# Column sums moved to the first stage, row sums to TensorE, and a tile's back end to the next period

### What does this kernel compute?

```python
# layer 0: attention on 4x4 block means, upsampled and batch-normalised
g   = group_norm(x)                              # 32 channels a group
xr  = g.reshape(b, c, 16, 4, 16, 4).mean((3, 5))
q, k, v = split(einsum('bchw,oc->bohw', xr, w_qkv))      # 8 heads of 32
out = softmax(l2norm(q) @ l2norm(k).T * temperature) @ v
x   = x + batch_norm(w_proj @ bilinear_64x64(out))
# layer 1: on groups of 32 channels, gx = group_norm(x)
xh, xw = gx.mean(3), gx.mean(2)                  # row and column means
gated  = gx * sigmoid(w1 @ xh + b1) * sigmoid(w1 @ xw + b1)
x1     = instance_norm(gated) * gamma + beta
x2     = w_pw @ depthwise3x3(gx) + biases
fmap   = resize(abs(rfft2(gx)).mean(-1)) * w_fp.sum(1) + b_fp
wts    = softmax(x1.mean) . x2 + softmax(x2.mean) . x1
x      = x + gx * sigmoid(wts + fmap)
```

### What does the change do?

Column sums of x + low are no longer folded by Pool in the tile stage. Pool folds x in the first stage, in place in its slot; VectorE's pooling reads the folded quarter; the sums go to memory. In the low stage TensorE computes the low part's column sums. In the tile stage VectorE adds the low part to x in place with a running sum, normalises into the other buffer by quarters, and no longer reduces rows: TensorE takes row sums from the row transform's zero frequency. The arguments, sigmoids and products of tile i run in the period of tile i+1, the added mean moves from ScalarE to VectorE, the frequency map's copy from VectorE to ScalarE, and two turns stand ahead of the group sum.

```diff
@@ Pool, first stage (new)
+            def fold1(b, s):
+                n = b * TPB + s
+                pool.wait_ge(xl[s % XR], 16 * (2 * b + s // XR + 1))
+                pool.wait_ge(scalar_squares.sem, scalar_squares.at(n, "sq"))
+                rows = xr[s % XR].rearrange("p (r a w) -> p r a w", r=PH, a=4)
+                pool.tensor_tensor(rows[:, :, 0:2], rows[:, :, 0:2], rows[:, :, 2:4], op=ALU.add).then_inc(pool_fold.done("twos"), 1)
...
+                pool.tensor_tensor(four.rearrange("p (r w) -> p r w", r=PH), rows[:, :, 0], rows[:, :, 1],
+                                   op=ALU.add).then_inc(pool_fold.done("fours"), 1)
...
+                pool.tensor_tensor(fold, four[:, 0:512], four[:, 512:1024], op=ALU.add).then_inc(pool_fold.done("c0"), 1)
...
+                pool.tensor_tensor(colx[:, s, :], fold[:, 0:64], fold[:, 64:128], op=ALU.add).then_inc(pool_fold.done("cols"), 1)
@@ VectorE, first stage
             def pool1(b, s):
-                dve.wait_ge(xl[s % XR], 16 * (2 * b + s // XR + 1))
+                dve.wait_ge(pool_fold.sem, pool_fold.at(b * TPB + s, "fours"))
...
-                dve.tensor_reduce(pooled[0][:, s, :].rearrange("p (r c) -> p r c", r=PH),
-                                  xr[s % XR].rearrange("p (r a c e) -> p r c a e", r=PH, a=4, c=PW),
-                                  axis=AX.XY, op=ALU.add).then_inc(vector_pool.done("pool"), 1)
+                dve.tensor_reduce(pooled[0][:, s, :], fours[s % 2].rearrange("p (l e) -> p l e", e=4),
+                                  axis=AX.X, op=ALU.add).then_inc(vector_pool.done("pool"), 1)
@@ TensorE, low stage
+                for k in range(2):
+                    pe.wait_ge(vector_low.sem, vector_low.at(b, f"add1{k}"))
+                    for t in range(TPB):
+                        ins = mm(bank[4][:, t * W:(t + 1) * W], ylow[k][:, t * P:(t + 1) * P], colup[:, k * W:(k + 1) * W],
+                                 start=(k == 0 and t == 0), stop=(k == 1 and t == TPB - 1))
+                    ins.then_inc(tensor_low.done(f"cu{k}"), 1)
@@ VectorE, low stage
+                    dve.wait_ge(tensor_low.sem, tensor_low.at(b, f"cu{k}"))
                     dve.tensor_tensor(ylow[k], ylow[k], part[k][0], op=ALU.subtract).then_inc(vector_low.done(f"rest{k}"), 1)
@@ TensorE, tile stage
+            def row_sums(i):
+                pe.wait_ge(scalar_spectrum.sem, scalar_spectrum.at(i, "b3"))
+                pe.wait_ge(scalar_gate.sem, scalar_gate.at(i, "exprow"))
+                for t in (E_COS, O_COS):
+                    for g in range(NG):
+                        ins = mm(bank[7][32 * g:32 * g + 32, 256:320], AH[:, :, t, 0], rsel[:, (2 * g + t) * 64:(2 * g + t + 1) * 64],
+                                 start=(t == E_COS), stop=(t == O_COS))
+                ins.then_inc(tensor_gate.done("rows"), 1)
...
             def period(i, u, n, new=True):
                 for k in range(4):
                     row_transform(i, k)
                     if new:
                         up(i + 1, 1 - u, k)
+                if back:
+                    arguments(i - 1, 0)
+                row_sums(i)
+                if back:
+                    arguments(i - 1, 1)
+                row_gate(i)
+                if new:
+                    stats(i + 1, 1 - u)
+                nyquist(i)
+                if back:
+                    arguments(i - 1, 2)
+                    arguments(i - 1, 3)
                 weight_map(i)
-                constant(i)
-                nyquist(i)
                 for k in range(4):
-                    column_transform(i, k, new)
-                    if new and k == 1:
-                        stats(i + 1, 1 - u)
+                    column_transform(i, k)
+                if new:
+                    turn_fill(i + 1, 1 - u, 0)
+                    turn_fill(i + 1, 1 - u, 1)
+                constant(i)
+                if new:
+                    column_gate(i + 1)
                 group_sum(i)
...
-                arguments(i, new)
@@ VectorE, tile stage
-                dve.tensor_reduce(RC[:, 0:64], X[u].rearrange("p (h w) -> p h w", h=64),
-                                  axis=AX.X, op=ALU.add).then_inc(vector_front.done("rows"), 1)
+                dve.scalar_tensor_tensor(XS[:, s], XS[:, s], 1.0, pair[0][:, :], op0=ALU.mult, op1=ALU.add,
+                                         accum_out=PAR[u][:, 16 + 2 * q:17 + 2 * q]).then_inc(vector_front.done(f"add{q}"), 1)
...
+            def add_mean(i, u, q):
+                dve.wait_ge(vector_back.sem, vector_back.at(i, f"mul{q}"))
+                r = ARG_ROWS[q]
+                dve.tensor_scalar(SIG[r], SIG[r], 0.5, MEAN, ALU.mult,
+                                  ALU.add).then_inc(vector_out.done(f"mean{q}"), 1)
```

More of the change, by code:

```diff
@@ L95, in constants @@
     c["up_gram"] = np.concatenate([kk[:P], kk[P:]], axis=1)
+    c["col_up"] = np.concatenate(np.split(np.einsum("q,wr->qrw", up.sum(axis=0), up).reshape(2 * P, 64), 2), axis=1)
     c["ident"] = np.eye(P)
@@ L99, in constants @@
     c["group_cols"] = np.tile(np.kron(np.eye(NG), np.ones((GC, 1))), (1, HH))
+    rsel = np.zeros((2, HH, 2, NG, 2, HH, 2))
+    for j in range(2):
+        for e in range(2):
+            for h in range(HH):
+                rsel[j, h, e, 2 * j + e, :, h, :] = np.array([[1, 1], [1, -1]]) / 16
+    c["row_sel"] = rsel.reshape(P, NG * 2 * 64)
     c["chan_sel"] = np.tile(np.eye(GC), (NG, 1))
     return {"c_" + n: np.ascontiguousarray(a, dtype=np.float32) for n, a in c.items()}
-ARG_PAIRS = [2, 0, 1, 2]
 ARG_ROWS = [0, 1, 3, 2]
@@ L223, in build @@
         junk1 = carve(PIX, BF16)
+        fours = [carve(PH * W) for _ in range(2)]
+        fold = carve(512)
+        colx = carve(TPB * W).rearrange("p (t w) -> p t w", t=TPB)
         at[0] = mark
@@ L233, in build @@
         ones = carve(P)
+        colu = carve(TPB * W)
         at[0] = 0
@@ L249, in build @@
         SIG = [carve(1024) for _ in range(4)]
-        TR = carve(2048)
         JUNK = carve(PIX, BF16)
         ROWS = carve(1024).rearrange("r (p x) -> r p x", p=2)
-        RC = carve(P)
-        CATS = [carve(P) for _ in range(2)]
+        CCL = carve(2 * W)
+        RC = carve(64)
+        RS = carve(64)
+        CS = carve(64)
+        MEAN = carve(1)
         FRL = carve(GC)
@@ L275, in build @@
         tensor_setup = steps("tensor_setup", ["argw", "p", "const"])
+        pool_fold = steps("pool_fold", ["twos", "fours", "c0", "c1", "c2", "cols"])
+        cx_stored = sem("column_sums_of_x_stored")
+        cu_stored = sem("column_sums_of_low_stored")
+        cols_landed = sem("column_sums_landed")
+        scalar_low = steps("scalar_low", ["cu"])
         vector_pool = steps("vector_pool", ["pool", "sum"])
@@ L422, in store_quarter, with period @@
             def store_quarter(i, q):
-                sp.wait_ge(scalar_back.sem, scalar_back.at(i, f"mean{q}"))
+                sp.wait_ge(vector_out.sem, vector_out.at(i, f"mean{q}"))
                 r = ARG_ROWS[q]
                 sp.dma_start(out_tiles[i][:, r * 1024:(r + 1) * 1024], SIG[r]).then_inc(stored[r], 16)
-            def period(i, u, load=True):
+            def period(i, u, load=True, new=True):
+                if new:
+                    load_columns(i + 1)
                 if load:
@@ L433, in period @@
                 map_out(i, 0)
+                map_in(i, 0)
+                map_out(i, 1)
+                map_in(i, 1)
                 if begun(i - 1):
@@ L449, in _ @@
             period(NT - 2, 0, load=False)
-            period(NT - 1, 1, load=False)
+            period(NT - 1, 1, load=False, new=False)
             for q in range(4):
@@ L464, in _ @@
             pool.dma_start(upmat[:, :], a["c_upsample"]).then_inc(upl, 16)
+            def fold1(b, s):
[4 more added lines that the diff above has]
+                pool.tensor_tensor(rows[:, :, 0:2], rows[:, :, 0:2], rows[:, :, 2:4], op=ALU.add).then_inc(pool_fold.done("twos"), 1)
+                pool.wait_ge(pool_fold.sem, pool_fold.at(n, "twos"))
+                if begun(n - 2):
+                    pool.wait_ge(vector_pool.sem, vector_pool.at(n - 2, "pool"))
+                four = fours[s % 2]
+                pool.tensor_tensor(four.rearrange("p (r w) -> p r w", r=PH), rows[:, :, 0], rows[:, :, 1],
+                                   op=ALU.add).then_inc(pool_fold.done("fours"), 1)
+                pool.wait_ge(pool_fold.sem, pool_fold.at(n, "fours"))
+                pool.tensor_tensor(fold, four[:, 0:512], four[:, 512:1024], op=ALU.add).then_inc(pool_fold.done("c0"), 1)
+                pool.wait_ge(pool_fold.sem, pool_fold.at(n, "c0"))
+                pool.tensor_tensor(fold[:, 0:256], fold[:, 0:256], fold[:, 256:512], op=ALU.add).then_inc(pool_fold.done("c1"), 1)
+                pool.wait_ge(pool_fold.sem, pool_fold.at(n, "c1"))
+                pool.tensor_tensor(fold[:, 0:128], fold[:, 0:128], fold[:, 128:256], op=ALU.add).then_inc(pool_fold.done("c2"), 1)
```

(174 more changed lines are left out.)

400 lines of the change are left out of this document (201 added, 199 removed).

### What does the profiler show before the change?

The page is one execution under the profiler, slowest core; times in us unless marked ns, Lnnn a source line. Parts: engine busy times, 40 slices in busy tenths (PEclk is TensorE's granted clock), DMA queues, the critical chain, the costliest instruction groups (busy, mean ns, idle before and its releaser), DMA issues.

```text
span 9066.0 us, 133747 instructions
## 1 busy us (share of the span) xinstructions
PE 7070.6 (78%) x43910; PEld 5587.3 (62%) x43910; DVE 6304.8 (70%) x8715; ACT 5310.6 (59%) x6631; POOL 1558.1 (17%) x1194
## 2 busy tenths in 40 slices
PE   4777777776888788887888878888788888888887
PEld 3555555534666666666666666666666666666665
DVE  6666666567777777777777777777777777777776
ACT  4333333303666666666666666666666666666666
POOL 0000000012222222222222222222222222222221
PEclk7666666678888888888888888888888888888888
DMA  6333333234222222222222222222222222222222
GB/s 251 148 148 148 148 147 144 79 78 110 94 97 86 88 86 89 102 86 88 86 89 102 86 88 86 88 99 91 88 86 86 97 94 87 88 86 92 98 88 74
DMA packets 557431, 928.79 MB, mean 102 GB/s; under 512 B 423408, under 2 KB 457168, under 8 KB 524624
## 3 DMA queue, kind: packets, MB, share of 16 engines
q1 hardware_dynamic: 557280, 928.24, 28.7%
q0 software_dynamic: 112, 0.05, 0.0%
HBM read 614.67 MB, written 313.52 MB: 102 GB/s over the span
## 4 chain that ended last, share of the span: by engine, by line
issue 39%; PE 26%; POOL 16%; DVE 10%; ACT 3%; DMA 3%; SPq 2%; DVEq 0%; POOLq 0%; ACTq 0%
POOL arena L501 8%; POOL arena L495 7%; PE pair L1382 4%; PE pair L1408 4%; DVE arena L763 3%; PE pair L1489 3%; PE pair L1224 3%; DMA arena<-map_turn 2%; PE pair L1266 2%; PE pair L1270 2%; PE pair L1256 2%; PE pair L1245 1%; SPq L419 1%; PE pair L1229 1%; DVE arena L806 1%
## 5 line engine op out<-in xcount | busy, mean ns | idle before, releaser
L1382 PE MATMUL pair<-turn,arena 128*128 128x164 f32 x8192 | 1385.9, 324 | 297.9 <-ACT arena L618 297.9
L1382 PEld LDWEIGHTS pair<-turn,arena 128*128 128x128 f32 x8192 | 1262.9, 205 | 329.4 <-ACT arena L618 329.4
L1408 PEld LDWEIGHTS pair<-dft_row,arena 128*128 128x128 f32 x8192 | 1213.6, 235 | 204.4 <-ACT arena L681 186.9
L1408 PE MATMUL pair<-dft_row,arena 128*128 128x128 f32 x8192 | 1298.4, 324 | 2.6 <-ACT arena L625 1.5
L1489 PE MATMUL pair<-arena,argw 32*128 32x512 f32 x2048 | 743.3, 1108 | 632.4 <-DMA arena<-map_turn 524.9
L1144 DVE SCALAR_TENSOR_TENSOR arena<-arena 128x1024 f32<-128x1024 f32 x512 | 623.5, 1279 | 712.3 <-ACT arena L681 712.3
L976 DVE TENSOR_TENSOR arena<-arena,pair 128x1024 f32<-128x1024 f32 x512 | 624.2, 1219 | 520.8 <-PE pair L1358 509.6
L1438 PE MATMUL pair<-arena,dft_col 64*128 64x256 f32 (+1 forms) x8192 | 936.7, 378 | 0.0
L491 POOL TENSOR_TENSOR arena<-arena 128x1 f32<-128x1 f32 x127 | 69.6, 548 | 4726.2 <-DVE arena L1086 4726.2
L1489 PEld LDWEIGHTS pair<-arena,argw 32*128 32x128 f32 x2048 | 225.4, 304 | 980.7 <-DMA arena<-map_turn 556.6
L588 ACT ACTIVATE arena<-arena 128x4096 bf16<-128x4096 f32 x128 | 463.2, 3619 | 601.7 <-DVE arena L976 601.7
(11 more groups left out here) (215 smaller groups left out, 12474.5 us busy)
## 6 DMA issues: line engine op xcount, KB each, us to landing
arena<-in_x SPq DMA_DIRECT2D x256, 2048.0 KB, 7.7
out<-arena SPq DMA_DIRECT2D x512, 512.0 KB, 2.6
arena<-low SPq DMA_DIRECT2D x768, 68.0 KB, 2.1
low<-arena SPq DMA_DIRECT2D x96, 256.0 KB, 2.8
map_turn<-arena SPq DMA_DIRECT2D x256, 64.0 KB, 1.6
arena<-map_turn SPq DMA_DIRECT2D x1024, 16.0 KB
arena<-in_w_qkv_t SPq DMA_DIRECT2D x1, 3072.0 KB, 12.3
low<-arena SPq DMA_DIRECT2D x96, 32.0 KB, 2.7
```

The lines of the kernel that those rows point to most:

```text
L1382: ins = mm(at_, X[u][:, (c0 + c) * P:(c0 + c + 1) * P], turn[:, :], start=True, stop=True)
L1408: ins = mm(bank[2 + 2 * (k % 2) + c // 4][:, (c % 4) * P:(c % 4 + 1) * P], data, dft_row[:, :], start=True, stop=True)
```

### What were the times without the change?

| | us |
|---|---|
| median of 3 runs | 9063.64 |
| lowest, highest | 9060.18, 9072.75 |
| profiled execution | 9067.82 |
| its span | 9066.0 |
| busy: TensorE, VectorE, ScalarE, Pool | 7070.6, 6304.8, 5310.6, 1558.1 |
| VectorE busy between 250 and 1600 us | 837.49 |
| TensorE busy between 2000 and 5000 us, granted clock | 2394.98, 0.85 |
| one image of the first stage | 114.8 |
| one period of the tile stage | 54.05 |

### Did it help?

Slower: a run takes 1.9% more time than it did.

The changed kernel took 9245.49 us (median of 4 runs, 9234.56 to 9259.84) against 9068.19 us before (median of 4 runs as well): a ratio of 1.019, with a 95% interval of 1.016 to 1.0219. The profiled execution took 9251.4 us.

A forecast was written before the change was run, and what follows sets the result against it. Bound by the first stage's chain through VectorE, ScalarE and TensorE, which Pool's fold joins, and by TensorE's and ScalarE's waits in the tile stage: 9064 + 870 + 70 - 610, about 9390 us, range 9130 to 9620.

The forecast's parts named there:

- The sign of being wrong that was named: Tile stage: a period falling to TensorE's own work, 46 us, would save 1020 us, 8985 in all; faster given 0.14.
- A head with a tile: First stage: a head with a tile's pooling goes from 8.0 us to about 17, 9 more, in four heads an image.
- The first stage's term: First stage: pooling waits for Pool's fold, the fold for ScalarE's square; +55 us for each of 15 images, about +870 in all.
- The four tiles in a row: First stage: the next image's four tiles go from about 19 us to about 43, of which some 20 are new on the path.
- The low stage's term: Low stage: column sums of the low part add matmuls to its chain, about +70 us.
- the tile period: Tile stage: the new order fills waits, taking a period from 54.05 us to 48.5 to 50, about -610 us in all.
- the hand count: Tile stage: the new order followed through, giving a period of 48.5 to 50 us with some 44 us of TensorE work.

### Why the prediction came true, with its terms off

**The direction held, and the first stage lost its time for the reason given; that the sum came out slower was in part luck.** The forecast was slower, 9390 us, since the first stage would lose more than the tile stage gains. The kernel took 9245 us against 9068: the first stage lost 1005 us (870 forecast), the short low stage 123 (70), and the tile stage won 945 (610). With the two losses as forecast and the gain as measured the sum would have been 9059 us, no change at all. The sign of being wrong that was named, a tile period of 46 us, nearly came about with 46.5; the kernel was slower all the same only because the losses were 188 us larger than forecast.

**The main cause is that Pool's fold stood behind ScalarE's square on the image's chain.** In four heads of each image the order is maximum, exponentials, square (3.6 us), Pool's two folds (6.9 us), pooling, scaling. The chain passes between VectorE, ScalarE and Pool, and each link waits for the one before. A head with a tile went from 8.0 to 17.1 us, as forecast (17). With the fold made ahead of the square, at nearly the same length (6.4 us) and still needed by the pooling (and the column sums stored one load earlier, which alone is worth 88 us), the kernel took 8337.9 us: 908 us less than the change as made and 730 less than before it. Its first stage was 125 us longer than before the change, in place of 1005. So the order on the chain lost most of the time, and Pool's adds as such at most that rest. The Trainium skill (GPSIMD Engine Reference, section 3.1, Elementwise — side-by-side cycle accounting) gives 4497 ns for an add of 2048 f32 elements on GpSimd; the trace agrees, with 4501 ns.

**The first stage's term, 870 us for 1005, was short mostly by a wait that the diff shows.** The forecast was 55 us for an image; in the timeline it is about 64. The heads gave 36, as forecast. The four tiles in a row gave 27 us instead of about 20, because Pool stood still 6.5 us before its last add of an image's first tile: the store that frees its buffer was issued behind a load that itself waited for this image's first fold. With the store issued one load earlier and nothing else changed, the kernel took 9157.9 us, 88 us less. The other 47 us or so of the miss were not taken apart.

**The low stage's term, 70 us for 123, was short too.** Each of 32 halves waits 2.3 to 3.2 us for the eight new matmuls in its subtraction, and the next image's product, behind those matmuls in TensorE's order, comes about 2.7 to 3.6 us late.

**The step that failed most is the tile period.** Followed through the new order it came out at 48.5 to 50 us, with some 44 us of TensorE's work in it. Measured are 46.5: TensorE is busy 42.8 us of it (4696 of 5100 us) and idle 3.7, where the hand count left 4.5 to 6. Two things were mis-sized. The waits were filled more fully than reckoned: TensorE was idle 10.4 us of a period before the change. And the work ran faster than in the kernel before, which the hand count had no term for: the granted clock was 0.85 before and 0.93 after, a matmul of the row transform took 324 ns and then 279, and so TensorE's busy time fell from 43.6 to 42.8 us although 306 matmuls a period became 330. That term of the sum was -610 us for -945. It and the two short terms have opposite signs, so that the total came out 145 us high where this term alone was 335 off: luck, too.

**What carried the tile stage.** With the arguments, sigmoids and products put back to the end of their own period, and all else of the change kept, the kernel took 10951 us and a period 60.2 us (54.05 before the change). So in this order of work the moved back end is needed for the gain; the work taken from VectorE, ScalarE and Pool does not bring it alone. That kernel also keeps two turns ahead of the group sum, so that less work than before the change stands between the maps' loads, which wait for that sum, and the arguments; no run has the lighter work in the old order. So how the 7.5 us divide stays open.

### What carries over to other kernels?

When work moves to an idle engine, look at which chain it joins and what it must wait for. An in-place fold inherits the wait of every other reader of its buffer; here a buffer of its own took that wait away at no cost in the adds (6.4 us against 6.9). A queue that issues in order couples a store to the load ahead of it, which cost 6.5 us an image here: ask for each store what the instruction before it waits for. And a wait can cost more than its length where the granted clock falls behind it: with the back end put back, a period lost 9.5 us of TensorE's idle time and another 4.2 us in the same matmuls, at a granted clock of 0.82 in place of 0.93.

### What did the runs show of the hardware?

Some of VectorE's operations stand still while Pool (GpSimd) adds. With Pool folding beside the heads and VectorE pooling from the slot, as before the change, the mean scaling of 128x256 in SBUF took 1104 ns instead of 351, a product of 128x512 took 2.48 us where it was 0.69, and two products of 128x256 with a scalar 3.04 us where they were 0.88. The reduction of 4096 elements (4410 ns in both), the copy of 128x512 from PSUM (692) and the reciprocal of 128x1024 (6553) did not change. The kernel before has the same: VectorE's product of one element, beside Pool's add, took

```profile
4047.30 2.23 DVE L1089 TENSOR_TENSOR arena<-arena 128x1 f32<-128x1 f32 x1 [0.66 <-POOL arena L491]
```

until Pool's add ended, as Pool's timeline of the kernel before shows:

```profile
4047.17 2.35 POOL L495 TENSOR_TENSOR arena<-arena 128x1024 f32<-128x1024 f32 x1
```

In the changed kernel, without that add, the same product takes 0.16 us. The Trainium skill (GPSIMD Engine Reference, section 8, Key points) says that GpSimd shares its SBUF interfaces with VectorE, with contention for instructions in a two-port mode or with two inputs from SBUF. The trace agrees for the products, with these numbers; for the scaling, which reads one tensor, no run here shows in which mode it ran.
